# Wr, Wk, Wv projections of a decoder layer: fp32 operands in place of split fp16 halves

**Profiler page.** The page is one execution under the profiler, slowest core; times in us unless marked ns, Lnnn a source line. Parts: engine busy times, 40 slices in busy tenths (PEclk is TensorE's granted clock), DMA queues, the critical chain, the costliest instruction groups (busy, mean ns, idle before and its releaser), DMA issues.

```text
span 629.2 us, 7574 instructions
## 1 busy us (share of the span) xinstructions
PE 461.8 (73%) x2579; PEld 276.3 (44%) x2579; DVE 488.7 (78%) x948; ACT 332.9 (53%) x481; POOL 293.8 (47%) x270
## 2 busy tenths in 40 slices
PE   0265798999899899986989989978978927320770
PEld 0253444555445445553546556545534613110650
DVE  5676588997998999988784754876398566999894
ACT  2523466556546546552645736634455647964454
POOL 4311378887858858550323342668322210028510
PEclk9996899999999999988899989989898977955685
DMA  8705000000010000030000000000000000000003
GB/s 292 253 1 168 0 2 0 2 0 1 1 34 2 0 2 0 2 133 1 2 1 1 2 0 1 2 1 1 1 1 1 2 2 0 0 0 0 2 6 128
DMA packets 13290, 16.39 MB, mean 26 GB/s; under 512 B 1728, under 2 KB 11073, under 8 KB 13252
## 3 DMA queue, kind: packets, MB, share of 16 engines
q1 hardware_dynamic: 13252, 15.90, 7.6%
HBM read 13.81 MB, written 2.10 MB: 25 GB/s over the span
## 4 chain that ended last, share of the span: by engine, by line
DVE 42%; PE 32%; ACT 10%; issue 8%; POOL 7%; DMA 1%; ACTq 0%; DVEq 0%; POOLq 0%
PE ps L1190 30%; DVE reg L700 11%; DVE reg L1134 3%; DVE reg L887 3%; DVE stats L706 3%; POOL reg L401 2%; DVE xres L700 2%; DVE reg L1114 2%; DVE reg L696 2%; DVE xres L697 2%; POOL reg L335 2%; DVE reg L697 2%; ACT reg L469 2%; ACT xres L680 1%; ACT reg L560 1%
## 5 line engine op out<-in xcount | busy, mean ns | idle before, releaser
L1190 PE MATMUL ps<-reg 128*128 128x512 f16 (+2 forms) x892 | 203.9, 387 | 25.9 <-ACT reg L567 8.7
L1190 PEld LDWEIGHTS ps<-reg 128*128 128x128 f16 (+2 forms) x892 | 113.8, 130 | 113.8 <-ACT reg L567 13.8
L427 POOL TENSOR_TENSOR reg<-reg 128x512 f16<-128x512 f32 x52 | 62.3, 1199 | 138.3 <-ACT reg L594 136.9
L1190 PE MATMUL ps<-vals,reg 128*128 128x257 f16 (+1 forms) x624 | 79.6, 278 | 0.3 <-POOL reg L427 0.3
L1190 PE MATMUL ps<-reg,keysT 128*128 128x512 f16 (+1 forms) x260 | 68.9, 400 | 0.8 <-ACT reg L519 0.8
L590 ACT ACTIVATE reg<-ps,reg 128x512 f32<-128x512 f32 x52 | 35.6, 685 | 62.3 <-PE ps L1190 62.2
L1190 PEld LDWEIGHTS ps<-vals,reg 128*128 128x128 f16 (+1 forms) x624 | 60.4, 99 | 18.4 <-issue 1.3
L441 POOL TENSOR_TENSOR reg<-reg 128x512 f32<-128x512 f32 x17 | 29.9, 1793 | 63.4 <-ACT reg L638 63.4
L887 DVE TENSOR_REDUCE reg<-ps 128x1 f32<-128x512 f32 x64 | 33.9, 567 | 28.9 <-PE ps L1190 28.7
L700 DVE SCALAR_TENSOR_TENSOR reg<-ps,reg 128x512 f32<-128x512 f32 x64 | 43.0, 673 | 15.4 <-issue 7.5
L700 DVE SCALAR_TENSOR_TENSOR reg<-ps,ffc,reg 128x511 f32<-128x511 f32 (+2 forms) x56 | 45.6, 823 | 9.6 <-ACT reg L525 7.2
(11 more groups left out here) (176 smaller groups left out, 768.9 us busy)
## 6 DMA issues: line engine op xcount, KB each, us to landing
xres<-in_x SPq DMA_DIRECT2D x4, 512.0 KB, 5.6
out<-xres SPq DMA_DIRECT2D x4, 512.0 KB, 2.9
reg<-in_xw SPq DMA_DIRECT2D x1, 1280.0 KB, 7.5
xres<-in_ctx SPq DMA_DIRECT2D x1, 1152.0 KB
reg<-in_xT SPq DMA_DIRECT2D x2, 514.0 KB, 7.8
reg<-in_xT SPq DMA_DIRECT2D x2, 513.0 KB, 4.0
reg<-in_WrT SPq DMA_DIRECT2D x1, 1024.0 KB, 7.2
reg<-in_WkT SPq DMA_DIRECT2D x1, 1024.0 KB, 9.3
```

The costliest lines, as they stand in the source:

```text
L427: eng.tensor_tensor(p16[1][:, s], p32[:, s], p16[0][:, s], ALU.subtract).then_inc(S["p_lo"], 1)
L1190: return eng.matmul(out_, lhsT, rhs, start=start, stop=stop, skip_group_check=loose)
```

**Timings so far.**

| what | value |
|---|---|
| time, median of 3 | 628.39 us |
| profiled execution: time, span | 631.02 us, 629.2 us |
| TensorE (PE) busy | 461.8 us, 73% |
| VectorE (DVE) busy | 488.7 us, 78% |
| ScalarE (ACT) busy | 332.9 us, 53% |
| GpSimd (POOL) busy | 293.8 us, 47% |
| DMA in the first two 40ths of the span | 292 and 253 GB/s |
| chain that ended last | DVE 42%, PE 32%, ACT 10%, issue 8%, POOL 7% |

**Reference program.**

```python
def _L0_attn_ref(x, Wr, br, Wk, bk, Wv, bv, Wo, bo, time_decay, U):   # H*HS = 1024
    R = (_time_interp(x, EPS_R) @ Wr.T + br).reshape(n, t, H, HS)
    K = (_time_interp(x, EPS_K) @ Wk.T + bk).reshape(n, t, H, HS)
    V = (_time_interp(x, EPS_V) @ Wv.T + bv).reshape(n, t, H, HS)
    ...   # e = exp(clip(W + K)), cumulative sums of e*V and e, eu = exp(clip(U + K))
    WKV = A / B
    out = (jax.nn.sigmoid(R) * WKV).reshape(n, t, -1) @ Wo.T + bo
    return out
```

**Change tried.** The weights are loaded into `wrkv` as fp32 and used there; the interpolated inputs stay fp32; each projection is two fp32 matmuls of 512 columns. The halves, and the work that made them, are gone. The three weight loads are issued after the context and the cross-attention weights. `kblk`, which shared the raw weights' space, has its own. The factor 16 * 64 that lay half on the weights, half on the inputs lies on the inputs alone.

```diff
-            for i, n in enumerate(("WrT", "WkT", "WvT")):
-                load(w32[:, i], a[n].rearrange("(k p) n -> p k n", p=P), "d_wrkv")
             eng.wait_ge(S["ctx_zero"], 1)
             load(ctx32[:, 0:KT - 1], ...)
...
             load(WK[0:DB, 1], a["xWk"][P:D2], "d_xw")
+            for i, n in enumerate(("WrT", "WkT", "WvT")):
+                load(wrkv[:, i], a[n].rearrange("(k p) n -> p k n", p=P), "d_wrkv")
...
-            def interpolate_low(j, i):                      # GpSimd
-                n = 3 * j + i
-                eng.wait_ge(S["xi_hi"], n + 1)
-                eng.tensor_tensor(xi[1][:, j % 2, i], xint[n % 2], xi[0][:, j % 2, i], ALU.subtract).then_inc(S["xi_ready"], 1)
...
-            def interpolate_high(j, i):                     # ScalarE
...
-                eng.activation(xi[0][:, b, i], xint[n % 2], ACT.Copy).then_inc(S["xi_hi"], 1)
...
-            for i in range(3):
-                eng.wait_ge(S["d_wrkv"], 48)
-                eng.activation(wrkv[0][:, i], w32[:, i], ACT.Copy, scale=WS).then_inc(S["w_hi"], 1)
...
-                if n >= 2:                                  # VectorE, interpolate
-                    eng.wait_ge(S["xi_ready"], n - 1)
-                stt(xint[n % 2], xtc[:, b, :, 0:CH], XS * EPS_RKV[i], xtmp, ALU.mult, ALU.add).then_inc(S["xi_s"], 1)
+                if j >= 2:
+                    eng.wait_ge(S["r_ps"], CT * (j - 1))
+                stt(xi[:, b, i], xtc[:, b, :, 0:CH], PS * EPS_RKV[i], xtmp[:, n % 2], ALU.mult, ALU.add).then_inc(S["xi_s"], 1)
...
-            def weight_low(i):                              # VectorE
-
-                raw, parts = w32[:, i], [w[:, i] for w in wrkv]
-                eng.wait_ge(S["w_hi"], i + 1)
-                stt(parts[1], raw, WS, parts[0], ALU.mult, ALU.subtract).then_inc(S["w_ready"], 1)
-
-            for i in range(3):
-                weight_low(i)
...
                 if u == 0:                                  # TensorE, product
-                    eng.wait_ge(S["w_ready"], 3)
+                    eng.wait_ge(S["d_wrkv"], 48)
                 cs = slice(c * P, (c + 1) * P)
-                n = 0
                 for k in range(KC):
-                    for hw, hx in ((0, 0), (0, 1), (1, 0)):
-                        last = mm(ps[:, bank], wrkv[hw][:, i, k, cs], xi[hx][:, j % 2, i, k], n == 0, n == 5)
-                        n += 1
+                    last = mm(ps[:, bank], wrkv[:, i, k, cs], xi[:, j % 2, i, k], k == 0, k == KC - 1)
                 last.then_inc(S[done], 1)
```

More of the change, by code:

```diff
@@ L153, in take @@
             return v if dt == F32 else v.bitcast(dt)
-        wrkv = [take(3 * KC * HC, F16).rearrange("p (i k n) -> p i k n", i=3, k=KC) for _ in range(2)]
+        wrkv = take(3 * KC * HC).rearrange("p (i k n) -> p i k n", i=3, k=KC)
         wo = take(CT * C).rearrange("p (k n) -> p k n", k=CT)
@@ L159, in decoder_layer @@
         xi0 = at[0]
-        xi_all = take(2 * 2 * 3 * KC * CH, F16)
-        xi = [xi_all.rearrange("p (h b i k n) -> p h b i k n", h=2, b=2, i=3, k=KC)[:, h] for h in range(2)]
+        xi = take(2 * 3 * KC * CH).rearrange("p (b i k n) -> p b i k n", b=2, i=3, k=KC)
         xtt0 = at[0]
         xtt = take(2 * KC * CH)
-        xtmp, xsum = (xtt.rearrange("p (w k n) -> p w k n", w=2, k=KC)[:, w] for w in range(2))
-        xint = [xsum, w1q[:, :, :].rearrange("p k n -> p (k n)").bitcast(F32).rearrange("p (k n) -> p k n", k=KC)]
+        xtmp = xtt.rearrange("p (w k n) -> p w k n", w=2, k=KC)
         decw = take(HC, F16)
@@ L182, in decoder_layer @@
         at[0] = scratch0
-        w32 = take(3 * KC * HC).rearrange("p (i k n) -> p i k n", i=3, k=KC)
+        kblk = take(KT * 4 * P, F16).rearrange("p (k b n) -> p k b n", k=KT, b=4)
         ctx32 = xres[:, :, :].rearrange("p t n -> p (t n)")[:, 0:KT * D2].rearrange("p (k n) -> p k n", k=KT)
@@ L193, in decoder_layer @@
         v32 = take(2 * C).rearrange("p (k n) -> p k n", k=2)
-        kblk = w32.rearrange("p i k n -> p (i k n)").bitcast(F16)[:, 0:KT * 4 * P].rearrange("p (k b n) -> p k b n", k=KT, b=4)
         w2w = w2q[:, :, :].rearrange("p k n -> p (k n)")
@@ L253, in decoder_layer @@
                      "idents ones ctx_zero ramp_made td_zero xt_zero x_plus_bo "
-                     "w_hi w_ready dec_ready colprep "
+                     "dec_ready colprep "
                      "ctx_var ctx_seed ctx_normed kblk_hi kblk_ready kt_ps kt_even kt_odd "
                      "kq_ps kq_ready m2_ps wvo_copied vb_ps vb_ready xw_scaled xw_hi xw_ready v_ps v_sum v_hi v_even v_odd "
-                     "xi_u xi_s xi_hi xi_ready "
+                     "xi_u xi_s "
                      "k_ps kw_ps v_mm r_ps eu_out e_out er_out eu_clip e_clip "
@@ L350, in _ @@
                      allow_small_or_imprecise_dtypes=True).then_inc(S["ramp_made"], 1)
-            for i in range(3):
-                interpolate_low(0, i)
-            eng.wait_ge(S["w_ready"], 2)
             eng.memset(kblk[:, :, 3, DB:P], 0.0).then_inc(S["ctx_zero"], 1)
@@ L395, in _ @@
                     clip_eu(u + 1)
-                if u < CT * (NCH - 1) and 2 <= c < 5:
-                    interpolate_low(j + 1, c - 2)
                 if u < NU:
@@ L459, in interpolate @@
                     eng.wait_ge(S[f"d_xt{b}"], 16 * (j // 2 + 1))
-                if n:
-                    eng.wait_ge(S["xi_s"], n)
-                eng.activation(xtmp, xtc[:, b, :, 2:CH + 2], ACT.Copy, scale=XS * (1.0 - EPS_RKV[i])).then_inc(S["xi_u"], 1)
-            def interpolate_high(j, i):
[L465 to L468, removed]
-                eng.activation(xi[0][:, b, i], xint[n % 2], ACT.Copy).then_inc(S["xi_hi"], 1)
+                if n >= 2:
+                    eng.wait_ge(S["xi_s"], n - 1)
+                eng.activation(xtmp[:, n % 2], xtc[:, b, :, 2:CH + 2], ACT.Copy, scale=PS * (1.0 - EPS_RKV[i])).then_inc(S["xi_u"], 1)
             for i in range(3):
                 interpolate(0, i)
-                interpolate_high(0, i)
-            for i in range(3):
-                eng.wait_ge(S["d_wrkv"], 48)
-                eng.activation(wrkv[0][:, i], w32[:, i], ACT.Copy, scale=WS).then_inc(S["w_hi"], 1)
             seeds(0, KT, "ctx_var", "ctx_seed", 0)
             eng.wait_ge(S["ctx_normed"], 1)
-            eng.wait_ge(S["w_ready"], 2)
             for part, cs, dst in ((0, slice(0, P), slice(0, P)), (2, slice(P, D2), slice(0, DB)), (3, slice(P, D2), slice(0, DB))):
@@ L571, in _ @@
                     seeds(0, 2 * TPC, "y_var", "y_seed", u // CT - 1)
[L572 to L576, removed]
+                if u < CT * (NCH - 1) and 2 <= c < 5:
+                    interpolate(u // CT + 1, c - 2)
                 if u == NU - 7:
@@ L749, in _ @@
             interpolate(0, 2)
-            def weight_low(i):
-                raw, parts = w32[:, i], [w[:, i] for w in wrkv]
-                eng.wait_ge(S["w_hi"], i + 1)
-                stt(parts[1], raw, WS, parts[0], ALU.mult, ALU.subtract).then_inc(S["w_ready"], 1)
-            for i in range(3):
-                weight_low(i)
             eng.wait_ge(S["d_ctx"], 32)
@@ L812, in _ @@
             then(eng.tensor_tensor(vbias[up], vbias[up], vb16[up], ALU.subtract))
+            eng.wait_ge(S["idents"], 4)
             then(ts(vbias[up], vbias[up], ident32[up, DB + 1:DB + 2], ALU.mult))
@@ L977, in _ @@
                 if u == NU - 9:
-                    eng.wait_ge(S["xi_ready"], 3 * NCH)
+                    eng.wait_ge(S["xi_s"], 3 * NCH)
                     then(eng.memset(shift16, 0.0))
@@ L1251, in product @@
                 if c == 0:
-                    eng.wait_ge(S["xi_ready"], need)
+                    eng.wait_ge(S["xi_s"], need)
                 if u == 0:
-                    eng.wait_ge(S["w_ready"], 3)
+                    eng.wait_ge(S["d_wrkv"], 48)
                 cs = slice(c * P, (c + 1) * P)
-                n = 0
                 for k in range(KC):
-                    for hw, hx in ((0, 0), (0, 1), (1, 0)):
-                        last = mm(ps[:, bank], wrkv[hw][:, i, k, cs], xi[hx][:, j % 2, i, k], n == 0, n == 5)
-                        n += 1
+                    last = mm(ps[:, bank], wrkv[:, i, k, cs], xi[:, j % 2, i, k], k == 0, k == KC - 1)
                 last.then_inc(S[done], 1)
```

**Forecast.** The prediction took VectorE to hold the chain ahead of the loop and TensorE to be the fullest engine in it: 628.4 - 13 (earlier start) + 27 (41 more in the loop, 14 absorbed) = 642 us, range 631 to 656 us.

**After the run.** The kernel now needs 1.0% more time.

The changed kernel took 634.57 us (median of 4 runs, 633.05 to 636.88), the kernel before on the same chip 628.0 us (627.28 to 629.4). The ratio is 1.0105, 95% interval 1.0062 to 1.0148: slower by about 1%. The profiled execution took 633.05 us, its span is 631.1 us (631.02 and 629.2 before).

What follows compares the result with a forecast made beforehand.

Steps and rivals of the forecast that it cites:

- fp32 costs by columns: In the loop's projections on TensorE: a 512-column fp32 matmul costs 0.87 us against 0.65 us for three fp16, 41 us more.
- strongest way to the other side: In the loop: weight loads, not columns, set the 256-column fp32 record's time; steps have 4.6 us of records, kernel near 605 us.
- The loop absorbs 14 us of these 41: In the loop: idle time, 16.2 us before the fp16 matmuls and some at the ends, absorbs 14 us; growth 27 us.
- The input halves gone from ScalarE and GpSimd help to absorb it: In the loop: less work on these engines helps absorb the added TensorE time; counted within the 14 us, no own size.
- 13 us sooner ahead of the loop: Ahead of the loop: without VectorE's weight halves (6.92 us) and 3 MB of loads, the loop starts near 60.5, not 73.48 us.

**Why the forecast of +14 us came out as +6.6 us.**

The main cause of the slower time is the price of the fp32 matmuls on TensorE. The kernel with everything of the change but these matmuls (fp16 matmuls kept, no halves made, zeros in place of the low halves) took 609.91 us, 0.9667 of the time before, and ran 31 steps of the loop (from the first to the last exponential of K) in 184.7 us; with them the steps took 214.7 us and the kernel 634.57 us, 1.0105 of the time before. That 30 us in the loop is more than all else that the change wins.

- *fp32 costs by columns, 0.87 us for a matmul of 512 columns against 0.65 us for the three fp16 ones it replaces, 41 us in the loop.* Right. Quiet steps went from 5.83 us with 27 records to 7.10 us. With 5.83 / 27 = 0.216 us for each of the nine records that stayed, the twelve new ones take (7.10 - 9 x 0.216) / 12 = 0.43 us, 0.86 us a matmul. Over 32 steps 1.27 us each is 41 us. The Trainium skill gives the warm spacing of matmuls as N / 2.4 GHz + about 2.5 ns, 215.7 ns at 512 columns (TensorE: Matmul & The Clock Gate, "Wait — 56ns, not 53.3ns?"), and says that true fp32 takes four passes through the array (FP8 and Floating Point Precision, "TensorE Precision Notes"). The trace agrees with both: 0.216 us, and four times that for a matmul. The forecast's strongest way to the other side, that the weight loads and not the columns set the 256-column record's time, is refuted by the same step of 7.10 us.
- *The loop absorbs 14 us of these 41.* This is the step that failed: the mechanism was right, the term was mis-sized. The loop absorbed 22 us, and the stretch from the first projection to the first score product grew by 18.9 us and not 27. At TensorE's own pace the 31 steps before need 3 x 4.1 + 28 x 5.83 = 175.5 us and took 193.8, so 18.3 us were idle; after, 3 x 5.37 + 28 x 7.10 = 214.9 us, and they took 214.7. All idle time was filled. The waits printed ahead of the fp16 matmuls, 16.2 us, were read as partly lasting; the distances between the steps would have shown 18 us, none of them in quiet steps. The other 3 to 4 us lie at the two ends of the loop, and about 1.7 of them, by estimate, are no idle time: the kernel before ran its first 3.3 us of projections at a granted clock of 0.50, the changed kernel at 1.00. With only the loads' order undone the first 4.06 us ran at 0.58, and the second exponential of K came 9.06 us after the first projection and not 7.36. Nothing in the forecast speaks of that; it is luck.
- *The input halves gone from ScalarE and GpSimd help to absorb it.* Next to nothing of it. With that work put back into the changed kernel the kernel stood at 1.0101 times the time of the kernel before, against 1.0105, and the 31 steps took 1.3 us more. The same work costs 9.0 us where the matmuls are fp16 (193.6 against 184.7 us). The slower TensorE hides it.
- *13 us sooner ahead of the loop, because VectorE made weight halves and 3 MB of loads, 10.6 us, stood in front.* The size was nearly right, 14.5 us, and it reached the loop whole: with this part mostly alone (input halves kept, the weights' low halves zero) the kernel took 0.9845 of the time before. The causes were named in part. VectorE did hold the chain: in the kernel before TensorE had the last of the cross-attention weights at 24.30 us and then waited 8.20 us for VectorE. But the weight halves were the smaller share. With all halves gone and only the loads' order undone, the loop started 7.05 us later than in the changed kernel and the kernel took 1.0221 times the time before, because TensorE's first matmuls wait for the last of the cross-attention weights, which landed 7.4 us later. Putting the weight halves back on top of that moved the start by 1.95 us. The remaining 5.5 us were the input halves of the first chunk, which the forecast did not name. These prices hold in this order of undoing; weight halves made with the loads in their new order were not run.

The sum that the traces give is -14.5 + 18.9 = +4.4 us up to the attention, which the change leaves alone, against +6.6 us (interval +3.9 to +9.3) of the medians; the difference of about 2 us is within the scatter of single executions. Both misses of the forecast, 8 us less growth in the loop and 1.5 us more won ahead of it, went the same way.

**What to carry to other kernels.**

An engine that sets the pace in the quiet steps but waits in others hides part of what is added to it: take the distances from step to step, subtract its own pace from each, and the sum is what can be hidden. Once that is used up, relief of the other engines is worth next to nothing (1.3 us here), while the same relief pays with the shorter matmuls (9.0 us). On this kernel the loads' order together with the weight halves moved the loop's start by 9.1 us with fp16 matmuls (73.48 to 64.38 us) and by 9.0 us with fp32 ones (67.99 to 58.99 us), so this gain does not need the fp32 matmuls, and a change of several parts should be timed part by part.

**What the runs showed of the hardware.**

- A lighter TensorE was granted a lower clock. With one fp16 matmul of three kept and no halves made, 15 records a step in place of 27, the granted clock was 0.88 from 80 to 150 us and 0.83 from 150 to 220 us, a mix of the 1.2 and 2.4 GHz levels, with TensorE waiting up to 3.8 us between its pieces; with 27 records, in the same stretches, it was 1.00, as in the changed kernel. The mean duration of a 512-column fp16 record rose from 379 to 440 ns. How much time that cost is not shown, since VectorE was busy 98% of these stretches with either number.
- GpSimd's work beside VectorE's lengthened it. The subtraction of 33x1024 elements on VectorE took 3.03 us in the kernel before, where a GpSimd subtraction had started 0.2 us ahead of it and ran 2.14 us; in the changed kernel, without it, 1.22 us. The two timelines:

```profile
8.38 2.14 POOL L335 TENSOR_TENSOR reg<-reg 128x1024 f16<-128x1024 f32 x1 [2.58 <-ACT reg L469]
8.58 3.03 DVE L743 TENSOR_TENSOR reg<-reg 33x1024 f32<-33x1024 f32 x1
```

```profile
8.55 1.22 DVE L711 TENSOR_TENSOR reg<-reg 33x1024 f32<-33x1024 f32 x1
```

  The Trainium skill calls the port pair that the two engines share an "exclusive lock", held for its whole instruction by whichever starts first; of VectorE's instructions it counts those with two inputs in SBUF, against a GpSimd instruction that reads SBUF (SBUF — State Buffer, "SBUF: two separate sides"). The trace agrees within 0.2 us: GpSimd ends at 10.52 us, and 1.22 us after that is 11.74; VectorE's instruction ends at 11.61. A second pair in the kernel before fits as well: GpSimd's subtraction ends at 18.86 us, and VectorE's sum of two inputs, 1.23 us when alone, starts at 17.64 and ends at 19.95.
